# Sixth chunk mixed on VectorE, and four of sixteen diagonals of the last three chunks added in pairs ahead of TensorE

## The chip, the cores and the metric

The kernel runs on one core of one Trainium2 chip. The metric is device time in microseconds (us) of one execution; the median of three runs is given. The profile is of one execution of its own. Engines: PE is TensorE, PEld its weight loads, DVE is VectorE, ACT is ScalarE, POOL is GpSimd, SP is SyncE; SPq and POOLq are their DMA queues.

## What is computed

8,192 tokens (128 sequences of 64) of 128 numbers each. Every token attends across its own 16 heads, not across the sequence, with a causal mask over the heads; then a mixture of experts (the best 2 of 8) and a shared expert follow.

```python
x = x + tanh(g_xattn) * attention(layernorm(x), ctx)      # per token: 16x16 scores over 16 heads of 8
h = layernorm(x)
logits = h @ router_w.T + experts_bias
rw, sel = top_k(logits, 2); rw = softmax(rw)
moe = sum over the 2 chosen e of rw_e * (silu(h @ w1[e]) * (h @ w3[e])) @ w2[e]
shared = (silu(h @ sw1) * (h @ sw3)) @ sw2
x = x + tanh(g_ffn) * (moe + shared)
```

## The kernel before

The tokens go through in nine chunks, numbered 0 to 8: 4, 8, 8, 8, 8, 8, 8, 8 and 4 tiles of 128 tokens.

**Attention.** DVE multiplies query and key by diagonals of the 16x16 head matrix (`qk`, lines 841 and 846), takes the maximum and the differences (`max`, `sub`), ACT does the exponentials (`exp`), and DVE multiplies them with the values (`pv`, line 873). Diagonal g pairs head q with head q-g, so its product is (16-g)*8 columns wide per tile. PE adds the sixteen products up: a matmul with the identity adds each product into the PSUM tile `ps_o` (`SUM`, lines 1278 and 1280; the lower and the upper half of the heads apart, so diagonals 0 to 7 take two). DVE divides (`att`, line 902) and adds the input (`x1`). `pv` is a ring of six products.

**Routing.** After the second layer norm (inverse deviations `inv1` and `inv2` on POOL, lines 721 and 724) PE turns the rows (`turn`) and forms the logits, DVE picks two experts (`top`), places every row (`pos`) and keeps the table of blocks (`tab`). POOL scatters the rows to the DRAM buffer `rows_in` (`scatter`, line 746), each to its expert.

**Experts.** Work goes in units of two: 72 routed units (two blocks of 128 rows, one in one case) and 32 shared units (two tiles). A routed unit is: SP loads the blocks `xr` (line 618) and the expert's weights `wq`; PE turns the rows (`tr`, line 1318), multiplies (`upR`, line 1352), ACT and DVE gate (`sil`, `eo`, line 1053), PE multiplies down (`down`, line 1385), ACT scales by the router's weight (`yr`), and POOL scatters the rows to the DRAM buffer `ybuf` (`post`, line 754). `xr` holds 16 blocks, so block b is loaded after the post of block b-16 has landed; `yr` holds six units. From block 104 on (the first of chunk 7) DVE copies the weights from a store on the chip (`copy`, line 1064). Chunks 0 to 5 share one run of blocks, chunks 6 to 8 a second one; SP fills its open ends with zeros (`zero`) once the last table is known.

**The end of a chunk** goes two ways. In chunks 0 to 5 ACT writes the scaled shared part to `xo`, POOL adds the residual with an accumulating DMA (`res`, line 762), and two more add the experts' two results from `ybuf` (`acc`, line 771). In the chunks of `PLAIN` (before: 6 to 8) DVE writes shared part plus residual (`shared`, line 1070), SP reads the two results back into the free `pv` buffer (`back`, line 634), and DVE adds them (`mix`, lines 1077 and 1082). Then SP writes the chunk out (`result`, line 641).

**The order** on every engine is made by `planned()`: a list scheduler over all units, with a preference for each kind of work in `URG` and a window in which a later, preferred one may go first in `AHEAD`. The engines then run their lists in order.

`add` (line 881) and the lists `ADDED` and `SUMMED` (lines 75 and 76) are there before, with `ADDED` empty: an odd diagonal g that stands in it is added by DVE to diagonal g-1, and PE sums only the rest.

```python
def add(m, g):
    dve.wait_ge(s["pv"], NH * m + g + 1)
    into = tiled(diag(pv, PV, m, g - 1), n)[:, :, HD:]
    nc.vector.tensor_tensor(into, into, tiled(diag(pv, PV, m, g), n), ALU.add).then_inc(s["add"], 1)
```

Of the kernel before, what the change touches and what calls it, by code (L numbers as in the profile page):

```python
# [5 lines left out]
def gated_attention_moe(nc, x, ctx_in, g_xattn, g_ffn, router_w, experts_bias, w1, w3, w2, sw1, sw3, sw2, out):  # L6
# [47 lines left out]

    PLAIN = range(CHUNKS - 3, CHUNKS)

    SCALED = OFF[PLAIN[0]] // 2
    LATE = {c: 2 * sum(TILE[a] for a in PLAIN if a < c) for c in PLAIN}

# [69 lines left out]
    def planned():  # L129
        URG = {('sp', 'load'): -69.4, ('dve', 'ln1a'): -175.7, ('pool', 'inv1'): -83.9,  # L130
               ('dve', 'scores'): 234.7, ('act', 'ln1b'): -133.5, ('act', 'exp'): -27.1,
               ('dve', 'values'): 20.1, ('pe', 'sums'): -78.7, ('dve', 'sum'): 82.3, ('dve', 'chain'): -6.6,
               ('act', 'chain'): 41.4, ('pool', 'inv2'): -24.9, ('pe', 'chain'): -98.1, ('act', 'again'): 41.4,
               ('dve', 'tab'): -90.8, ('pool', 'scatter'): -79.9, ('pool', 'residual'): -48.4,
               ('pool', 'gather'): -125.1, ('sp', 'result'): -78.4, ('act', 'nsum'): 95.5,
               ('dve', 'slow'): -28.4, ('sp', 'zero'): -29.7, ('sp', 'back'): -10.7, ('dve', 'mix'): -5.5,
               ('sp', 'block'): -144.6, ('dve', 'copy'): -16.3, ('pe', 'turn'): -54.9, ('act', 'xrT'): -87.3,
               ('pe', 'upR'): 39.3, ('pool', 'post'): -16.9, ('pe', 'upS'): 56.1, ('act', 'sil'): -38.4,
               ('dve', 'eo'): -70.4, ('pe', 'down'): -112.1, ('act', 'yr'): -76.5, ('act', 'scaled'): -244,
               ('dve', 'xo'): -76.2}  # L140
        AHEAD = {'back': 1.5, 'block': 0.8, 'chain': 0.2, 'copy': 0.2, 'down': 0, 'eo': 0, 'exp': 0.4,
                 'gather': 0.8, 'inv1': 0.8, 'inv2': 0.8, 'ln1a': 0.2, 'ln1b': 0.4, 'post': 0.4,
                 'residual': 0.8, 'result': 1.5, 'scatter': 3, 'scores': 0.2, 'sil': 0.2, 'slow': 1.5,
                 'sum': 0.4, 'sums': 3, 'tab': 0, 'turn': 0.2, 'upR': 0, 'upS': 0, 'values': 0.2, 'xrT': 0.8}
        HOP = .15
# [28 lines left out]
        def put(engine, name, key, dur, deps):  # L174
            streams.setdefault((engine, name), []).append((key, dur, deps))
# [4 lines left out]
        for c in range(CHUNKS):  # L180
# [248 lines left out]
    with stack:  # L429
# [155 lines left out]
        def _(sp):  # L585
# [853 lines left out]
```

## Time and profile before

| | |
|---|---|
| median of three runs | 568.05 us (566.85 to 568.71) |
| the profiled execution, its own time | 571.73 us |
| its span | 570.0 us |
| PE busy | 461.5 us (81%) |
| DVE busy | 463.7 us (81%) |
| ACT busy | 343.5 us (60%) |
| POOL busy | 350.1 us (61%) |
| DMA, mean over the span | 150 GB/s, 85.51 MB |

The profiled execution is 3.68 us slower than the median; its span lies 1.73 us inside its own time. Busy time of POOL leaves out the short gap that its queue needs between two DMA issues, so 61% understates how full it is. An average over the span hides the stages: which engine is full is to be read stage by stage.

### The profile page before, as it was taken

To read this page: it belongs to the slowest core of one execution; us is meant where nothing else is said; L and a number is where in the kernel's file an instruction comes from. 1 tells how busy PE (TensorE), PEld (TensorE's weight loads), DVE (VectorE), ACT (ScalarE), POOL (GpSimd) and SP (SyncE) were. 2 spreads that over 40 slices of the span, in tenths; PEclk is the share of its full clock that TensorE was granted. 3 is DMA by queue.
4 is the path that set the end of the run, shared out by engine and by line. 5 is a ranking of instruction groups with operands and counts; after the bars stand their busy time and mean duration, and the time that the engine had idled before them with its cause. 6 is when DMAs were issued, how large, how long until landed. Compare 5 with 4: busy or idle time off the path is not lost.

```text
span 570.0 us, 11670 instructions
## 1 busy us (share of the span) xinstructions
PE 461.5 (81%) x3016; PEld 386.1 (68%) x3016; DVE 463.7 (81%) x1001; ACT 343.5 (60%) x1103; POOL 350.1 (61%) x367
## 2 busy tenths in 40 slices
PE   0255864981999999999999999999799999978760
PEld 0244442651768976987798689968699988877750
DVE  8999899999799999999999999999586337543224
ACT  4418639727885994899499759932582544433220
POOL 2100622387157778776777677887747778787471
PEclk9996885996799999999999999999799999998895
DMA  6601130016645692677168645752655565669587
GB/s 226 172 5 69 38 116 5 6 42 184 191 116 140 184 260 67 191 203 217 50 207 210 183 131 184 214 155 65 184 167 160 159 202 120 162 152 216 170 221 256
DMA packets 61024, 85.51 MB, mean 150 GB/s; under 512 B 10094, under 2 KB 35962, under 8 KB 60960
## 3 DMA queue, kind: packets, MB, share of 16 engines
q1 hardware_dynamic: 49440, 59.18, 35.6%
q0 software_dynamic: 11232, 25.58, 17.3%
q8 instruction: 27, 0.44, 0.3%
q14 instruction: 37, 0.30, 0.2%
q10 hardware_dynamic: 288, 0.00, 0.0%
HBM read 59.14 MB, written 25.71 MB: 149 GB/s over the span
## 4 chain that ended last, share of the span: by engine, by line
PE 46%; DVE 17%; POOL 12%; issue 9%; ACT 7%; DMA 5%; SPq 2%; DVEq 0%; POOLq 0%; ACTq 0%
PE ps_g L1352 14%; PE ps_y L1385 10%; PE ps_o L1280 8%; PE ps_g L1334 6%; POOL rows_in L746 6%; DVE work L841 4%; DVE work L846 4%; PE ps_o L1278 4%; POOL ybuf L754 3%; ACT xn L1129 3%; DVE pv L873 3%; POOL rstd L721 2%; PE ps_r L1318 2%; DMA ybuf<-yr,xr 2%; DMA xr<-rows_in 1%
## 5 line engine op out<-in xcount | busy, mean ns | idle before, releaser
L754 POOL DMA_INDIRECT ybuf<-yr,xr x142 | 145.0, 1021 | 72.5 <-issue 47.7
L746 POOL DMA_INDIRECT rows_in<-xn,idx x128 | 143.0, 1117 | 39.1 <-issue 38.8
L1352 PE MATMUL ps_g<-xrT,wq 128*128 128x128 f32 x1136 | 144.0, 282 | 6.6 <-ACT xrT L1223 6.3
L1352 PEld LDWEIGHTS ps_g<-xrT,wq 128*128 128x128 f32 x1136 | 136.6, 197 | 8.6 <-ACT xrT L1223 7.6
L1385 PE MATMUL ps_y<-w2s,eo 128*128 (+1 forms) x824 | 114.4, 283 | 15.9 <-issue 5.9
L1385 PEld LDWEIGHTS ps_y<-w2s,eo 128*128 128x128 f32 x824 | 105.0, 196 | 30.1 <-issue 24.9
L1053 DVE TENSOR_TENSOR eo<-sil,ps_g 128x512 f32<-128x512 f32 (+1 forms) x104 | 70.0, 674 | 50.4 <-PE ps_g L1352 36.3
L1280 PE MATMUL ps_o<-pv,ident 128*128 128x512 f32 (+9 forms) x288 | 102.2, 476 | 2.8 <-DVE pv L873 2.8
L873 DVE TENSOR_TENSOR pv<-ex,ct 128x512 f32<-128x512 f32 (+21 forms) x144 | 90.4, 651 | 7.1 <-PE ps_o L1280 5.6
L841 DVE TENSOR_TENSOR work<-xn,ct 128x512 f32<-128x512 f32 (+21 forms) x144 | 93.6, 651 | 1.4 <-issue 1.1
L846 DVE TENSOR_REDUCE work<-work 128x64 f32<-128x512 f32 (+21 forms) x144 | 92.6, 648 | 0.0
L1223 ACT COPY xrT<-ps_r 128x256 f32<-128x256 f32 (+1 forms) x72 | 26.4, 366 | 90.2 <-PE ps_r L1318 89.2
L1216 ACT ACTIVATE sil<-ps_g 128x512 f32<-128x512 f32 (+1 forms) x104 | 61.2, 591 | 27.2 <-PE ps_g L1352 14.7
L1280 PEld LDWEIGHTS ps_o<-pv,ident 128*128 128x128 f32 x288 | 51.2, 195 | 26.4 <-issue 13.8
L1334 PE MATMUL ps_g<-xnT,ws 128*128 128x256 f32 x256 | 65.7, 404 | 0.0
L721 POOL TENSOR_TENSOR rstd<-ve,mhalf 128x8 f32<-128x8 f32 (+1 forms) x18 | 30.3, 1686 | 56.6 <-ACT ve L1156 53.4
L1278 PE MATMUL ps_o<-pv,ident 128*128 128x256 f32 (+11 forms) x144 | 46.2, 404 | 18.6 <-DVE pv L873 16.9
L1129 ACT ACTIVATE xn<-x,shift,rstd 128x128 f32<-128x128 f32 x128 | 53.0, 486 | 8.2 <-POOL shift L724 8.0
L1237 ACT ACTIVATE yr<-ps_y,xr 128x128 f32<-128x128 f32 x142 | 44.5, 366 | 20.1 <-PE ps_y L1385 18.0
L1334 PEld LDWEIGHTS ps_g<-xnT,ws 128*128 128x128 f32 x256 | 49.7, 204 | 7.5 <-issue 1.4
L1278 PEld LDWEIGHTS ps_o<-pv,ident 128*128 128x128 f32 x144 | 27.2, 200 | 38.3 <-issue 32.9
L1288 PE MATMUL ps_o<-ident,xn 128*128 128x128 f32 x64 | 12.6, 332 | 29.2 <-ACT xn L1129 29.1
(129 smaller groups left out, 498.5 us busy)
## 6 DMA issues: line engine op xcount, KB each, us to landing
wq<-wall SPq DMA_DIRECT2D x104, 256.0 KB
xr<-rows_in SPq DMA_DIRECT2D x142, 65.0 KB, 2.6
xo<-ybuf POOLq DMA_DIRECT2D x10, 512.0 KB, 7.1
xt<-in_x SPq DMA_DIRECT2D x7, 512.0 KB, 5.0
ct<-in_ctx SPq DMA_DIRECT2D x7, 512.0 KB, 6.2
out<-xo SPq DMA_DIRECT2D x7, 512.0 KB
xo<-x POOLq DMA_DIRECT2D x5, 512.0 KB
ybuf<-yr,xr POOLq DMA_INDIRECT x142
```

The source lines that it names most:

```text
L746: pool.indirect_dma_start(rows_in, bass.IndirectOffsetOnAxis(ap=idx[:, c % 2, k, t:t + 1], axis=0), xn2[:, c % XN, k, t], None).then_inc(s ...
L754: pool.indirect_dma_start(ybuf, bass.IndirectOffsetOnAxis(ap=xr_i[:, BLOCK[c, r + a] % XG, D + 1:DW], axis=0), yr[:, i % YR, a], None, bou ...
L841: nc.vector.tensor_tensor(tiled(diag(prod, PR, m, g), n), xn1[:, 0:n, g * HD:], ch[:, :, 0:WIDTH[g]], ALU.mult).then_inc(s["qk"], 1)
L846: nc.vector.tensor_reduce(sc[:, 0:n, g - 1:NH, g - 1], paired(diag(prod, PR, m, g - 1), n), X, ALU.add).then_inc(s["score"], 1)
L873: nc.vector.tensor_tensor(paired(diag(pv, PV, m, g), n), ex[:, 0:n, g:NH, g].unsqueeze(3).broadcast_to([P, n, NH - g, HD]), by_head(ch)[:, ...
L1053: nc.vector.tensor_tensor(eo[:, n % 2, :, 0:w], sil[:, n % 2, :, 0:w], ps_g[n % 2][:, 1, :, 0:w], ALU.mult).then_inc(s["eo"], 1)
L1129: nc.scalar.activation(dst[:, t], src[:, c % 2, t], ACT.Identity, bias=shift[w][:, c % 2, t:t + 1], scale=rstd[w][:, c % 2, t:t + 1]).then ...
L1278: last = nc.tensor.matmul(OUT[:, 0, 0:TILE[m], g * HD:], ident[:], products[:, :, 0:split], start=(g == 0), stop=(g == SUMMED_LOW[m]))
L1280: last = nc.tensor.matmul(OUT[:, 1, 0:TILE[m], max(g * HD - HALF_D, 0):], ident[:], products[:, :, split:], start=(g == 0), stop=(g == SUM ...
L1334: last = nc.tensor.matmul(ps_g[n % 2][:, half, q % HC], ws[:, q * P:(q + 1) * P], xnT[:, c % XT, t:t + 2], start=True, stop=True)
L1352: last = nc.tensor.matmul(ps_g[n % 2][:, half, q % HC, a * P:(a + 1) * P], wq[:, b % WR, q * P:(q + 1) * P], xrT[:, i % 3, a * P:(a + 1) * P],
L1385: last = nc.tensor.matmul(ps_y[:, a * D:(a + 1) * D], eo[:, n % 2, c, a * P:(a + 1) * P], w[:, c * D:(c + 1) * D], start=(c == 0), stop=(c ...
```

## The change

1. `PLAIN` takes in chunk 5, the sixth: its residual goes in with DVE's `shared`, its `res` and its two `acc` leave POOL, and `back` and `mix` come in. Its two results are read into `ex`, the buffer of the exponentials, once chunk 8 no longer needs it.
2. In chunks 6, 7 and 8 DVE adds diagonals 1, 3, 5 and 7 to 0, 2, 4 and 6; PE sums twelve products.
3. `URG` and `AHEAD` have other numbers, so every engine's list is another one.

```diff
-    PLAIN = range(CHUNKS - 3, CHUNKS)
+    PLAIN = range(CHUNKS - 4, CHUNKS)
...
-    LATE = {c: 2 * sum(TILE[a] for a in PLAIN if a < c) for c in PLAIN}
+    LATE = {c: 2 * sum(TILE[a] for a in range(CHUNKS - 3, c)) for c in PLAIN if c >= CHUNKS - 3}
...
-    ADDED = [[] for c in range(CHUNKS)]
+    ADDED = [[1, 3, 5, 7] if c >= CHUNKS - 3 else [] for c in range(CHUNKS)]
...
-        URG = {('sp', 'load'): -69.4, ('dve', 'ln1a'): -175.7, ('pool', 'inv1'): -83.9,
+        URG = {('sp', 'load'): 8.6, ('dve', 'ln1a'): -75, ('pool', 'inv1'): -138, ('dve', 'scores'): 154.9,
...
-        AHEAD = {'back': 1.5, 'block': 0.8, 'chain': 0.2, 'copy': 0.2, 'down': 0, 'eo': 0, 'exp': 0.4,
+        AHEAD = {'back': 0.4, 'block': 3, 'chain': 0.4, 'copy': 0.2, 'down': 0.2, 'eo': 0, 'exp': 0.2,
...
-                put("sp", "back", ("back", c), 1.0, [(("post", covered(c)), 3.)] + waits(("SUM", CHUNKS - 1, SUMMED[-1][-1])))
+                put("sp", "back", ("back", c), 1.0, [(("post", covered(c)), 3.)] + waits(("SUM", CHUNKS - 1, SUMMED[-1][-1]), ("sum", CHUNKS - 1, 1)))
...
+        flat_ex = ex[:].rearrange("p t h j -> p (t h j)")
...
         def late(c, k):
             n = TILE[c]
+            if c == CHUNKS - 4:
+                return flat_ex[:, k * n * D:(k + 1) * n * D].rearrange("p (t d) -> p t d", t=n)
             return flat_pv[:, (LATE[c] + k * n) * D:(LATE[c] + (k + 1) * n) * D].rearrange("p (t d) -> p t d", t=n)
...
                 sp.wait_ge(s["o"], sums_to(CHUNKS - 1, NH))
+                if c == CHUNKS - 4:
+                    sp.wait_ge(s["sum"], 2 * CHUNKS)
```

Where the lists differ, at three places. Line numbers are those of each kernel; the new one is five lines longer from line 574 on.

On PE, the first part of chunk 7's sums, before:

```order
L1278 MATMUL ps_o<-pv,ident 128x8x56
L1280 MATMUL ps_o<-pv,ident 128x512
L1385 MATMUL ps_y<-w2s,eo 128x128 x4
L1278 MATMUL ps_o<-pv,ident 128x8x48
L1280 MATMUL ps_o<-pv,ident 128x512
L1278 MATMUL ps_o<-pv,ident 128x8x40
L1280 MATMUL ps_o<-pv,ident 128x512
L1278 MATMUL ps_o<-pv,ident 128x8x32
L1280 MATMUL ps_o<-pv,ident 128x512
```

and now:

```order
L1283 MATMUL ps_o<-pv,ident 128x512
L1285 MATMUL ps_o<-pv,ident 128x512
L1323 MATMUL ps_r<-ident,xr 128x128 x2
L1357 MATMUL ps_g<-xrT,wq 128x128 x8
...
L1283 MATMUL ps_o<-pv,ident 128x8x48
L1285 MATMUL ps_o<-pv,ident 128x512
L1390 MATMUL ps_y<-w2s,eo 128x128 x4
L1283 MATMUL ps_o<-pv,ident 128x8x32
L1285 MATMUL ps_o<-pv,ident 128x512
```

The odd diagonals (8x56 and 8x40 are 1 and 3) are gone, and expert work stands between the sums. The experts also stand further ahead: 47, 61 and 72 of the 104 units begin ahead of the first sum of chunks 6, 7 and 8 before, 50, 65 and 77 now; ahead of the last sum of chunk 8 it is 72 and 78. Up to chunk 4's sums PE's list is the same in both.

On DVE, the first products of chunk 7, before:

```order
L873 TENSOR_TENSOR pv<-ex,ct 128x896
L873 TENSOR_TENSOR pv<-ex,ct 128x832
L873 TENSOR_TENSOR pv<-ex,ct 128x768
L859 TENSOR_REDUCE sm<-ex 128x8x8
L873 TENSOR_TENSOR pv<-ex,ct 128x704
L1070 SCALAR_TENSOR_TENSOR xo<-ps_y,tg,x 128x256
L873 TENSOR_TENSOR pv<-ex,ct 128x640
```

and now:

```order
L878 TENSOR_TENSOR pv<-ex,ct 128x960
L878 TENSOR_TENSOR pv<-ex,ct 128x896
L1058 TENSOR_TENSOR eo<-sil,ps_g 128x512
L886 TENSOR_TENSOR pv<-pv 128x8x120
L1058 TENSOR_TENSOR eo<-sil,ps_g 128x512
L878 TENSOR_TENSOR pv<-ex,ct 128x832
L1058 TENSOR_TENSOR eo<-sil,ps_g 128x512
L878 TENSOR_TENSOR pv<-ex,ct 128x768
L886 TENSOR_TENSOR pv<-pv 128x8x104
```

The adds (line 886) stand two products behind the odd diagonal that they take, with gating work (line 1058) between.

On POOL, the end of the queue, before:

```order
L754 DMA ybuf<-yr,xr 16512x128 x10
L771 DMA xo<-ybuf 128x1024 x2
L754 DMA ybuf<-yr,xr 16512x128 x8
L771 DMA xo<-ybuf 128x1024
L429 UNCONDITIONAL_BRANCH
```

and now:

```order
L759 DMA ybuf<-yr,xr 16512x128 x8
L776 DMA xo<-ybuf 128x1024
L759 DMA ybuf<-yr,xr 16512x128 x8
L429 UNCONDITIONAL_BRANCH
```

One accumulating DMA of chunk 5 is gone ahead of the last eight posts and one behind them. Further up, chunk 5's `res` is gone, and posts 44 and 45 stand ahead of chunk 7's scatter now, not behind it. On SP the zero fill of the second run and chunk 5's `back` stand ahead of block 117; before, the zero fill stood behind block 118.

## Rows read from the trace of the kernel before

**Rows 1.** Windows: busy us (and instructions) of each engine by stage.

```profile
core 0: us, PE busy (x) PEld busy (x) DVE busy (x) ACT busy (x) POOL busy (x), PEclk, DMA share, GB/s
300.00:400.00 100.00, 98.04 (x666) 81.63 (x666) 97.58 (x221) 69.05 (x208) 77.13 (x75) 1.00 0.58 162
400.00:430.00 30.00, 26.83 (x206) 24.90 (x205) 20.07 (x64) 20.70 (x50) 18.81 (x19) 0.89 0.64 181
430.00:480.00 50.00, 49.04 (x365) 45.35 (x363) 24.83 (x85) 20.76 (x53) 37.96 (x44) 1.00 0.58 163
480.00:530.00 50.00, 41.38 (x333) 39.08 (x333) 23.77 (x45) 18.71 (x49) 39.39 (x39) 0.97 0.77 174
530.00:570.00 40.00, 18.42 (x135) 17.03 (x135) 11.59 (x20) 8.47 (x23) 17.19 (x17) 0.78 0.70 214
```

**Rows 2.** Groups by line, POOL: count, busy us, mean ns, idle before them.

```profile
L754 POOL DMA_INDIRECT ybuf<-yr,xr x142 | 145.0, 1021 | 72.5 <-issue 47.7 <-ACT yr L1237 23.9 <-DMA ybuf<-yr,xr 0.6
L771 POOL DMA_DIRECT2D xo<-ybuf x12 | 11.9, 1171 | 0.0
L762 POOL DMA_DIRECT2D xo<-x x6 | 6.0, 994 | 0.5 <-ACT xo L1228 0.5
```

**Rows 3.** Timeline, POOL: start us, duration us, idle before it in brackets.

```profile
416.61 1.35 POOL L754 DMA_INDIRECT ybuf<-yr,xr  x1 [0.30 <-issue]
424.06 1.02 POOL L754 DMA_INDIRECT ybuf<-yr,xr  x1 [6.10 <-issue]
```

**Rows 4.** Timeline, PE, at the turn of chunk 7 (line 1288).

```profile
406.39 1.08 PE L1288 MATMUL ps_o<-ident,xn 128*128 128x128 f32 x4 [3.15 <-ACT xn L1129]
407.26 1.91 PE L1385 MATMUL ps_y<-w2s,eo 128*128 x8
```

**Rows 5.** Timeline, PE: two routed units on end, from `tr` to `tr`.

```profile
482.65 0.38 PE L1318 MATMUL ps_r<-ident,xr 128*128 128x128 f32 x2
...
485.55 0.38 PE L1318 MATMUL ps_r<-ident,xr 128*128 128x128 f32 x2
```

**Rows 6.** Timeline, PE, chunk 7: starts of diagonals 1 and 5 and of what follows each.

```profile
376.87 0.92 PE L1278 MATMUL ps_o<-pv,ident 128*128 128x448 f32 x2
...
378.48 1.05 PE L1385 MATMUL ps_y<-w2s,eo 128*128 128x128 f32 x8
...
383.56 0.49 PE L1278 MATMUL ps_o<-pv,ident 128*128 128x192 f32 x2
...
384.75 0.39 PE L1278 MATMUL ps_o<-pv,ident 128*128 128x128 f32 x2
```

**Rows 7.** Groups by line and shape, DVE.

```profile
L873 DVE TENSOR_TENSOR pv<-ex,ct 128x960 f32<-128x960 f32 x7 | 8.0, 1144 | 0.0
L873 DVE TENSOR_TENSOR pv<-ex,ct 128x576 f32<-128x576 f32 x7 | 5.2, 745 | 0.0
L1082 DVE TENSOR_TENSOR xo<-xo,pv 128x512 f32<-128x512 f32 x4 | 2.8, 692 | 0.4
L1070 DVE SCALAR_TENSOR_TENSOR xo<-ps_y,tg,x 128x256 f32<-128x256 f32 x10 | 4.8, 477 | 3.6 <-PE ps_y L1385 3.3
L1053 DVE TENSOR_TENSOR eo<-sil,ps_g 128x512 f32<-128x512 f32 x102 | 69.2, 679 | 50.4 <-PE ps_g L1352 36.3 <-PE ps_g L1334 8.8 <-ACT sil L1216 2.9
```

**Rows 8.** Timeline, DVE: the end of chunk 8's sums, and its table of blocks.

```profile
439.32 0.42 DVE L902 TENSOR_TENSOR x<-ps_o,rs 128x256 f32<-128x256 f32 x1 [0.85 <-PE ps_o L1280]
...
478.67 0.27 DVE L998 TENSOR_SCALAR table<-gone,origin,slot 128x1 int32<-128x1 f32 x1
```

**Rows 9.** Timeline, POOL, while DVE forms chunk 7's products: one scatter, the next.

```profile
376.19 0.97 POOL L746 DMA_INDIRECT rows_in<-xn,idx  x1 [0.30 <-issue]
377.46 2.57 POOL L746 DMA_INDIRECT rows_in<-xn,idx  x1 [0.30 <-issue]
```

**Rows 10.** Timeline, the last 13 us: POOL, SP's queue.

```profile
556.93 1.01 POOL L771 DMA_DIRECT2D xo<-ybuf  x1
559.02 0.86 SPq L634 DMA_DIRECT2D pv<-ybuf  x2
562.45 4.46 SPq L641 DMA_DIRECT2D out<-xo  x4
```

More of the change, by code:

```diff
@@ L129, in planned @@
     def planned():
-        URG = {('sp', 'load'): -69.4, ('dve', 'ln1a'): -175.7, ('pool', 'inv1'): -83.9,
[L131 to L140, printed above, removed]
@@ L141, in planned @@
-        AHEAD = {'back': 1.5, 'block': 0.8, 'chain': 0.2, 'copy': 0.2, 'down': 0, 'eo': 0, 'exp': 0.4,
-                 'gather': 0.8, 'inv1': 0.8, 'inv2': 0.8, 'ln1a': 0.2, 'ln1b': 0.4, 'post': 0.4,
-                 'residual': 0.8, 'result': 1.5, 'scatter': 3, 'scores': 0.2, 'sil': 0.2, 'slow': 1.5,
-                 'sum': 0.4, 'sums': 3, 'tab': 0, 'turn': 0.2, 'upR': 0, 'upS': 0, 'values': 0.2, 'xrT': 0.8}
+        URG = {('sp', 'load'): 8.6, ('dve', 'ln1a'): -75, ('pool', 'inv1'): -138, ('dve', 'scores'): 154.9,
+               ('act', 'ln1b'): -71.1, ('act', 'exp'): -16, ('dve', 'values'): -74.4, ('pe', 'sums'): -100.7,
+               ('dve', 'sum'): 145.5, ('dve', 'chain'): -131.5, ('act', 'chain'): -8.8,
+               ('pool', 'inv2'): -12.4, ('pe', 'chain'): -153.6, ('act', 'again'): 39.2,
+               ('dve', 'tab'): -144.3, ('pool', 'scatter'): -89.2, ('pool', 'residual'): -88.3,
+               ('pool', 'gather'): -177.2, ('sp', 'result'): -76.8, ('act', 'nsum'): 151.4,
+               ('dve', 'slow'): -93.7, ('sp', 'zero'): -34, ('sp', 'back'): -1.8, ('dve', 'mix'): -128.1,
+               ('sp', 'block'): -144.4, ('dve', 'copy'): 86.6, ('pe', 'turn'): -41.7, ('act', 'xrT'): -107.7,
+               ('pe', 'upR'): 4.1, ('pool', 'post'): 74.5, ('pe', 'upS'): 79.9, ('act', 'sil'): -23.5,
+               ('dve', 'eo'): -142, ('pe', 'down'): -182.2, ('act', 'yr'): -55.6, ('act', 'scaled'): -181.9,
+               ('dve', 'xo'): -24}
@@ L145, in planned @@
+        AHEAD = {'back': 0.4, 'block': 3, 'chain': 0.4, 'copy': 0.2, 'down': 0.2, 'eo': 0, 'exp': 0.2,
+                 'gather': 0.2, 'inv1': 0.8, 'inv2': 1.5, 'ln1a': 3, 'ln1b': 1.5, 'post': 0.4, 'residual': 0,
+                 'result': 0.4, 'scatter': 0.4, 'scores': 0, 'sil': 0.2, 'slow': 0.4, 'sum': 1.5, 'sums': 0.4,
+                 'tab': 0, 'turn': 0.8, 'upR': 0.2, 'upS': 0, 'values': 0.2, 'xrT': 1.5}
         HOP = .15
```

## The prediction

> **What bounds the kernel now.** I read the windows by stage first, since the shares over the whole span hide the stages. From 300 to 400 us three engines are full at once [rows 1]: PE 98.04 of 100 us, DVE 97.58, and POOL 77.13 busy plus a gap of 0.30 us behind each of its 75 DMA issues [rows 9], so 99.6. From 430 to 480 PE is full (49.04 of 50) and POOL too (37.96 + 44 x 0.30 = 51.2), while DVE is half empty. From 480 to 530 POOL alone is full (39.39 + 39 x 0.30 = 51.1) and PE has 8.6 us free. In the last 40 us nothing is full: that is the tail of DMAs landing.
>
> Next the groups of POOL [rows 2]: 142 posts of 1.02 us, with more idle put down to its own issue gap (72.5) than to any awaited engine. Then POOL's timeline for its holes. Between 300 and 526 there is one: a post ends at 417.96 and the next starts at 424.06, behind 6.10 us [rows 3]. Its cause is on PE: the expert unit whose rows it scatters comes late, because PE stands 3.15 us at the turn of chunk 7 and then works at half clock, 1.91 us for eight matmuls [rows 4] against 1.05 us for eight of the same size [rows 6]; the granted clock of 400 to 430 is 0.89 [rows 1]. So the end of the program is set by POOL's queue of posts from 424 on, with PE close behind, and then by the tail. What delays or shortens POOL's queue counts in full. What PE saves counts only as far as it lets posts come earlier.
>
> **What is removed from PE.** An odd diagonal takes two matmuls. From the start of diagonal 1 to the next work are 1.61 us, of diagonal 5 1.19 us [rows 6]; between and beyond them I put 3 at 1.4 and 7 at 1.0. That is 5.2 us for a chunk of eight tiles, 2.6 for chunk 8, in all 13.0 us.
>
> **What is added to DVE.** No add stands in the trace. The nearest rows are the products of the same width: 960 columns 1,144 ns, 576 columns 745 ns [rows 7], so 1.04 ns a column. Adds of 960, 832, 704 and 576 columns are 1.14 + 1.01 + 0.88 + 0.75 = 3.8 us a chunk, half the columns in chunk 8 some 2.2: 9.8 us. Chunk 5's `shared` is four of 0.48, 1.9 us, in place of four scalings on ACT, which has 31 of 100 us free there [rows 1]: nothing. Six more expert units stand ahead of the last sum of chunk 8 than before, so six more `eo` of 0.68 [rows 7], 4.1 us. Together 15.8 us more ahead of chunk 8's `att`. In 300 to 430 DVE idles 2.4 + 9.9 = 12.3 us [rows 1]. If all of it is filled, `att` 8 comes 3.5 us later than 439.32 [rows 8]; if none, 15.8. Most of that idle lies at the turn of chunk 7, where DVE waits as PE does, so I let under half be filled: **+11, about 450**. `mix` of chunk 5, four of 0.69 [rows 7], 2.8 us, falls near 489, where DVE is half empty: nothing, unless its `back` is late. Then the `eo` of unit 91 and its weight copies queue behind it on DVE and PE's `down` behind those; there is no cover but the units under way on PE.
>
> **PE's line.** Behind the last sum of chunk 8 stood 32 units, now 26; of the six, five are routed. A routed unit takes 2.90 us when PE is never idle [rows 5], the shared one no more: 14.5 to 17.4, taken 16.5. PE ends at 11 - 16.5 = -5.5 us, with bounds 3.5 - 17.4 = -13.9 and 15.8 - 14.5 = +1.3. Chunk 8's table, at 478.67 [rows 8], waited for 7 routed and 5 shared units that PE did between; now 2 and 4 stand there. Five routed units at 2.90 are 14.5 us less, so the table comes at about 475 even with `att` 11 us late. Each sum of PE now waits for an add; behind it queue `down`s, then ACT's `yr`, then POOL's posts. That is why PE's saving does not simply arrive.
>
> **POOL's line.** Chunk 5's `res` is gone: 0.99 + 0.30 = -1.3 [rows 2]. One `acc` of chunk 5 ahead of the last posts: 1.17 + 0.30, taken at -1.3 as the ones near the end are 1.01 [rows 10]. The hole of 6.1 us: units stand three to five further ahead, so its post comes before POOL asks: -5.8 (0.30 remains). New waits: chunk 7's scatter behind `pos`, and chunk 8's `inv2` behind an `att` 11 us later; POOL stands there with its posts queued behind. Nothing shows their size; between 0 and the size of the hole that goes, 6, I take **+4**, nearer the upper end, as DVE is full there. Stretching: a scatter takes 0.97 us, the next one 2.57, while DVE forms products [rows 9]. The adds are more of such work; between 0 and their whole 9.8 us I take +1.5, since DVE does products or adds there all the time anyway and most of POOL's rows beside them keep 1 us. Sum: -1.3 - 1.3 - 5.8 + 4 + 1.5 = **-2.9 us**.
>
> **The tail.** Before, the second `acc` of chunk 5 is issued at 556.93, behind the last post; the results of chunks 5 to 8 go out together from 562.45 on and take 4.46 [rows 10]. Without it chunk 5's result can go earlier, and SP's queue no longer stands for it: -1 (bounds -4, if the outs no longer share their time, and +1, if the last chunk's `back` still starts when it did). SP's `back` of chunk 5 waits for chunk 8's sums, at 450, long done when it is due; block 117 queues behind it and behind the zero fill, and costs nothing while PE has units in hand.
>
> Later of the lines is POOL: -2.9, with the tail -3.9. The profiled execution took 571.73, so 567.8; the median of the runs is 3.7 lower, so **564.1 us**.
>
> **The rivals.**
> A, a larger gain. The waits I price at 4 are hidden, and nothing stretches: -1.3 - 1.3 - 5.8 - 1 = -9.4; PE's line allows it (-5.5, at best -13.9), and outs that don't share their time give 3 more. 556 to 559. For it: units stand further ahead all along. Against: DVE has no free time between 300 and 400 to be on time with. Chance 0.17.
>
> B, slower through POOL. While DVE works on two operands of its own memory, POOL's issue takes up to 1.6 us longer [rows 9]. If each add holds POOL for the whole of its time, 9.8 stands in place of 1.5: -3.9 + 8.3 = +4.4, 572.4. Against: the products read two operands as well, and most issues beside them take 1 us. Chance 0.10.
> The Trainium skill, "SBUF — State Buffer", Who interferes with whom, has such a rule: a VectorE operation with two inputs in SBUF contends with a GpSimd instruction that reads SBUF, and one of them fully blocks. By that rule the adds would give B's time; one issue in this trace that takes 2.57 us beside one of 0.97 agrees in part, as not every issue beside a product is held.
>
> C, slower through DVE. The chain of DVE through chunk 8 decides. With the waits between adds, sums and experts on top of 15.8, `att` 8 comes after 455, and chunk 8's rank and table, 14 to 16 us of PE's work behind it, come later than 478.67 less what the units ahead allow; beyond that point each us is a us at the end. At +22 it is +6, 574. For it: DVE 97.58 full for 100 us and given more. Against: the idle of 400 to 430, and expert units that stand between the sums in PE's order. Chance 0.13.
>
> D, no change. The tail swallows it: SP's blocks wait for posts to land and for the zero fill, whose place ahead of block 117 is new, and PE's free 8.6 us in 480 to 530 only grow. 566.4 to 569.7. Chance 0.12.
>
> That the change does not do what it says is out: the twelve adds and the four mixes stand in DVE's order, the odd diagonals are gone from PE's.
>
> **How the numbers follow.** Forecast 0.48, 560.5 to 566.3. About 0.3%, 1.7 us, is what a measurement of this kernel can tell from no change. Faster: the forecast and A, 0.48 + 0.17 = 0.65; same: D, 0.12; slower: B and C, 0.23. The range takes in A's 556 and D and most of B and leaves out most of C and gains beyond A: 555.5 to 572.
>
> **What would show it.** Right: no hole on POOL near 418, twelve adds of 0.5 to 1.2 us, `att` 8 near 450, chunk 8's table at 470 to 478, POOL without holes of over 4 us in all and its last post about 3 us earlier, outs of chunk 5 ahead of those of 6 to 8. Wrong: `att` 8 after 456; POOL waiting at chunk 7's scatter or chunk 8's `inv2` for more than 6 us; issues on POOL of 2 us and more at every add; PE standing at block 117 or behind `mix` 5.

## The result, and the profile after

The changed kernel takes **575.08 us** (median of five runs, 574.09 to 577.65) against 568.27 before: 1.0121 times as long, 95% interval 1.0088 to 1.0155. I had forecast 564.1, with a range of 555.5 to 572.0. The kernel became slower where I said faster, and the time lies outside the range. The profiled execution took 577.65 us, with a span of 575.8. All ratios below are of executions in the fast state alone, which leaves out one of the 12 of after_add_one_input and four of the 12 of old_then_new.

The windows by stage, of the changed kernel, as in [rows 1] and with 200 to 300 us ahead of them:

```profile
core 0: us, PE busy (x) PEld busy (x) DVE busy (x) ACT busy (x) POOL busy (x), PEclk, DMA share, GB/s
200.00:300.00 100.00, 93.43 (x623) 76.27 (x616) 91.83 (x177) 74.29 (x254) 78.38 (x71) 1.00 0.56 161
300.00:400.00 100.00, 90.26 (x651) 78.89 (x650) 89.18 (x182) 71.73 (x220) 76.61 (x72) 0.97 0.65 183
400.00:430.00 30.00, 27.80 (x189) 22.92 (x189) 28.44 (x70) 14.37 (x37) 23.67 (x24) 1.00 0.39 116
430.00:480.00 50.00, 42.56 (x311) 38.28 (x309) 35.34 (x129) 24.96 (x61) 37.68 (x42) 0.97 0.52 152
480.00:530.00 50.00, 40.24 (x314) 37.20 (x314) 25.50 (x50) 16.50 (x42) 34.12 (x34) 0.97 0.67 155
```

The first of these stretches in the kernel before:

```profile
200.00:300.00 100.00, 97.44 (x656) 80.44 (x655) 97.70 (x187) 79.74 (x272) 75.09 (x75) 1.00 0.59 171
```

From 200 to 300 us no add and no mix of chunk 5 runs (the first add starts at 327.45), and there the loss begins. POOL is busier (78.38 against 75.09) with fewer instructions (71 against 75): each takes longer. PE and DVE, full before, have 6.6 and 8.2 us free; they wait. From 300 to 400 PE and DVE lose as much again (7.8 and 8.4 us), and POOL does 72 instructions in 76.61 us, where it did 75 in 77.13.

POOL's groups by line, after, as in [rows 2]:

```profile
L759 POOL DMA_INDIRECT ybuf<-yr,xr x142 | 151.8, 1069 | 76.0 <-issue 41.4 <-ACT yr L1242 34.0 <-DMA ybuf<-yr,xr 0.3
L751 POOL DMA_INDIRECT rows_in<-xn,idx x128 | 148.1, 1157 | 38.5 <-issue 38.2 <-ACT ve L1161 0.3
L776 POOL DMA_DIRECT2D xo<-ybuf x10 | 10.2, 1200 | 0.0
L767 POOL DMA_DIRECT2D xo<-x x5 | 5.0, 1000 | 0.0
```

The 142 posts took 151.8 us, 145.0 before; the 128 scatters 148.1, 143.0 before. POOL's busy time over the span is 359.6 against 350.1 us, 9.5 more, although three DMAs of 2.7 us in all are gone. So 12.2 us are the same instructions taking longer. I call **held time** what an indirect issue takes over 0.97 us, summed over the 270 issues; counted issue by issue it is 26.7 us before and 38.5 after. Between 200 and 300 us it is 5.5 and 11.6, between 300 and 350 it is 1.5 and 6.0. POOL's last post ends at 564.54, 7.6 us later than before. Its waits did not grow: those of over 0.6 us, from 200 us on, come to 24.4 us, 24.3 before. So in these two executions POOL ends later by the longer work.

What such an issue waits for can be read off two rows. POOL, then DVE, of the changed kernel near 257 us (the DVE row groups two subtractions, the longer of which runs last):

```profile
256.34 0.98 POOL L759 DMA_INDIRECT ybuf<-yr,xr  x1 [0.30 <-issue]
257.62 1.93 POOL L759 DMA_INDIRECT ybuf<-yr,xr  x1 [0.30 <-issue]
```

```profile
256.88 1.82 DVE L859 TENSOR_TENSOR ex<-work,mx 128x512 f32<-128x512 f32 x2
```

The second post ends at 259.55, 0.85 us behind the end of the subtraction at 258.70. This is the pattern of all of them. Sorted by what DVE did 0.3 us after the issue began: beside one of the wide operations with two inputs in SBUF (products, subtractions, adds, `x1`, `mix`) 41 of 93 issues took over 1.3 us; beside anything else (reductions, gating with one input in PSUM, short routing work, nothing) none of 177. Before it was 22 of 66 and none of 204. In both kernels the held ones end 0.83 to 1.08 us behind the last such operation, most of them between 0.83 and 0.88.

Why only some are held can be read off too: what counts is the operation that runs at the moment when the issue begins. The first post above began 0.54 us ahead of the subtractions and took 0.98. Of all issues of the changed kernel, 37 of the 41 that began with more than 0.45 us of such an operation still to run were held, 4 of the 70 that began with less, and none of the 159 that began with none running; before it was 19 of 24, 3 of 66 and none of 180. (0.45 is 1.3 less the 0.85.) So the change put more issues behind the start of a long operation, 41 where it had been 24.

The places that the prediction spoke of, on POOL, after:

```profile
422.48 0.20 POOL L729 TENSOR_TENSOR shift<-nmean,rstd 128x8 f32<-128x8 f32 x1
423.19 1.11 POOL L759 DMA_INDIRECT ybuf<-yr,xr  x1 [0.51 <-issue]
424.60 0.98 POOL L759 DMA_INDIRECT ybuf<-yr,xr  x1 [0.30 <-issue]
425.89 0.98 POOL L759 DMA_INDIRECT ybuf<-yr,xr  x1 [0.31 <-issue]
...
493.64 0.98 POOL L759 DMA_INDIRECT ybuf<-yr,xr  x1 [0.30 <-issue]
499.94 0.98 POOL L759 DMA_INDIRECT ybuf<-yr,xr  x1 [5.31 <-ACT yr L1242]
```

The hole of 6.10 us at the turn of chunk 7 [rows 3] is gone, as forecast: the post that stood behind it starts at 425.89, right behind the one ahead of it. Its rows were ready at 408.34, 13.9 us earlier than before; but POOL itself came 7.6 us later there, so the post starts 1.8 us later than before. A new one of 5.31 us stands at 494.62. Its cause is on PE, around chunk 8's rank:

```profile
468.47 1.99 PE L1339 MATMUL ps_g<-xnT,ws 128*128 128x256 f32 x8
470.30 0.27 PE L1306 MATMUL ps_o<-ident,packed 128*128 128x128 f32 x1
473.61 0.19 PE L1312 MATMUL ps_o<-mask,below 128*128 128x40 bf16 x1 [3.04 <-DVE mask L932]
473.65 0.24 PE L1314 MATMUL ps_o<-mask,ones 128*128 128x32 bf16 x4
474.97 1.80 PE L1390 MATMUL ps_y<-w2s,eo 128*128 128x128 f32 x8 [1.08 <-ACT yr L1242]
```

The units that stood there before had been done earlier. From 461 to 482.7 us PE starts no routed unit's multiplication (line 1357) at all; it does shared units, whose results are not POOL's, and stands. POOL used up what `yr` held and ran dry.

Last, DVE: the adds by shape, the end of chunk 8's sums and its table, for [rows 7, 8]:

```profile
L886 DVE TENSOR_TENSOR pv<-pv 128x960 f32<-128x960 f32 x2 | 2.3, 1152 | 0.0
L886 DVE TENSOR_TENSOR pv<-pv 128x576 f32<-128x576 f32 x2 | 1.5, 748 | 0.0
```

```profile
457.64 0.42 DVE L907 TENSOR_TENSOR x<-ps_o,rs 128x256 f32<-128x256 f32 x1 [0.81 <-PE ps_o L1285]
...
478.82 0.27 DVE L1003 TENSOR_SCALAR table<-gone,origin,slot 128x1 int32<-128x1 f32 x1
```

An add costs what the product of its width costs (1,152 against 1,144 ns, 748 against 745). `att` 8 came 18.3 us later than before, the table at the same time as before.

### The profile page after: what moved, and what is told of

Its sections match the earlier page's. It is cut to its first block, busy times and chain, and to the rows that moved or that the text cites. A ratio compares the mean times of both kernels' runs of the same rounds, so it can differ in the third digit from the quotient of the medians.

```text
span 575.8 us, 11591 instructions
## 1 busy us (share of the span) xinstructions
PE 449.5 (78%) x2968; PEld 375.9 (65%) x2968; DVE 476.4 (83%) x1021; ACT 342.3 (59%) x1099; POOL 359.6 (62%) x364
## 3 DMA queue, kind: packets, MB, share of 16 engines
q1 hardware_dynamic: 49728, 60.23, 35.7%
## 4 chain that ended last, share of the span: by engine, by line
PE 30%; POOL 22%; DVE 16%; issue 15%; ACT 12%; DMA 3%; SPq 1%; POOLq 0%; DVEq 0%; ACTq 0%
PE ps_g L1357 11%; POOL rows_in L751 11%; PE ps_y L1390 8%; POOL ybuf L759 7%; PE ps_g L1339 5%; ACT xn L1134 4%; POOL rstd L726 3%; DVE work L846 3%; DVE pv L878 3%; PE ps_o L1285 3%; DVE work L851 3%; DMA ybuf<-yr,xr 2%; PE ps_r L1323 2%; ACT junk L1157 2%; ACT yr L1242 1%
## 5 line engine op out<-in xcount | busy, mean ns | idle before, releaser
L759 POOL DMA_INDIRECT ybuf<-yr,xr x142 | 151.8, 1069 | 76.0 <-issue 41.4
L751 POOL DMA_INDIRECT rows_in<-xn,idx x128 | 148.1, 1157 | 38.5 <-issue 38.2
L1390 PEld LDWEIGHTS ps_y<-w2s,eo 128*128 128x128 f32 x824 | 103.6, 194 | 42.3 <-issue 37.3
L1285 PE MATMUL ps_o<-pv,ident 128*128 128x512 f32 (+10 forms) x264 | 90.6, 466 | 5.4 <-DVE pv L878 5.4
L1221 ACT ACTIVATE sil<-ps_g 128x512 f32<-128x512 f32 (+1 forms) x104 | 61.2, 590 | 39.7 <-PE ps_g L1357 24.4
L1242 ACT ACTIVATE yr<-ps_y,xr 128x128 f32<-128x128 f32 x142 | 44.4, 364 | 35.7 <-PE ps_y L1390 31.7
L726 POOL TENSOR_TENSOR rstd<-ve,mhalf 128x8 f32<-128x8 f32 (+1 forms) x18 | 31.5, 1752 | 52.1 <-ACT ve L1161 48.2
L1285 PEld LDWEIGHTS ps_o<-pv,ident 128*128 128x128 f32 x264 | 46.2, 193 | 26.9 <-issue 12.0
L1339 PEld LDWEIGHTS ps_g<-xnT,ws 128*128 128x128 f32 x256 | 49.7, 204 | 10.2 <-DVE eo L1058 2.4
L1283 PE MATMUL ps_o<-pv,ident 128*128 128x256 f32 (+11 forms) x120 | 38.8, 405 | 20.1 <-DVE pv L878 16.9
L1283 PEld LDWEIGHTS ps_o<-pv,ident 128*128 128x128 f32 x120 | 21.4, 195 | 34.8 <-issue 31.6
L1134 ACT ACTIVATE xn<-xt,shift,rstd 128x128 f32<-128x128 f32 x60 | 24.0, 481 | 23.7 <-POOL shift L729 21.4
```

The source lines that it names most:

```text
L751: pool.indirect_dma_start(rows_in, bass.IndirectOffsetOnAxis(ap=idx[:, c % 2, k, t:t + 1], axis=0), xn2[:, c % XN, k, t], None).then_inc(s ...
L759: pool.indirect_dma_start(ybuf, bass.IndirectOffsetOnAxis(ap=xr_i[:, BLOCK[c, r + a] % XG, D + 1:DW], axis=0), yr[:, i % YR, a], None, bou ...
L1134: nc.scalar.activation(dst[:, t], src[:, c % 2, t], ACT.Identity, bias=shift[w][:, c % 2, t:t + 1], scale=rstd[w][:, c % 2, t:t + 1]).then ...
L1221: nc.scalar.activation(sil[:, n % 2, :, 0:w], ps_g[n % 2][:, 0, :, 0:w], ACT.Silu).then_inc(s["sil"], 1)
L1285: last = nc.tensor.matmul(OUT[:, 1, 0:TILE[m], max(g * HD - HALF_D, 0):], ident[:], products[:, :, split:], start=(g == 0), stop=(g == SUM ...
L1339: last = nc.tensor.matmul(ps_g[n % 2][:, half, q % HC], ws[:, q * P:(q + 1) * P], xnT[:, c % XT, t:t + 2], start=True, stop=True)
```

## The experiments

The verdicts, as ratios to the kernel before on the same chip. That kernel's own median moved between 567.2 and 568.9 from one series of runs to the next, so ratios are compared rather than times.

| kernel | us | ratio | 95% interval | held time, us |
|---|---|---|---|---|
| the change | 575.1 | 1.0121 | 1.0088 to 1.0155 | 38.5 |
| orders_only | 580.0 | 1.0200 | 1.0144 to 1.0255 | 36.5 |
| adds_only | 581.4 | 1.0239 | 1.0188 to 1.0291 | 33.9 |
| mix_only | 577.8 | 1.0186 | 1.0131 to 1.0241 | 30.0 |
| both_old_orders | 578.2 | 1.0206 | 1.0152 to 1.0259 | 36.2 |
| mix_kept_lists | 563.5 | 0.9923 | 0.9896 to 0.9950 | 30.3 |
| adds_kept_lists | 575.6 | 1.0138 | 1.0101 to 1.0175 | 29.8 |
| all_kept_lists | 571.7 | 1.0070 | 1.0047 to 1.0092 | 29.7 |
| after_without_adds | 581.0 | 1.0222 | 1.0182 to 1.0262 | 36.0 |
| before_one_input | 559.4 | 0.9790 | 0.9738 to 0.9841 | 10.2 |
| after_one_input | 562.3 | 0.9841 | 0.9788 to 0.9894 | 12.8 |
| downs_first | 569.9 | 1.0038 | 1.0000 to 1.0076 | 35.7 |
| adds_in_two | 568.4 | 0.9965 | 0.9934 to 0.9996 | 33.5 |
| add_one_input | 566.7 | 0.9988 | 0.9966 to 1.0010 | 26.7 |
| adds_dropped | 565.3 | 0.9943 | 0.9914 to 0.9972 | 28.9 |
| after_add_one_input | 573.0 | 1.0099 | 1.0068 to 1.0131 | 37.4 |
| old_then_new | 567.7 | 0.9964 | 0.9924 to 1.0004 | 29.9 |

### The three edits one by one, planned anew

```diff
 orders_only:      before, with the new URG and AHEAD
 adds_only:        before, with
+    ADDED = [[1, 3, 5, 7] if c >= CHUNKS - 3 else [] for c in range(CHUNKS)]
 mix_only:         after, with the old URG and AHEAD and
+    ADDED = [[] for c in range(CHUNKS)]
 both_old_orders:  after, with the old URG and AHEAD
```

> The kernel before with the new numbers in URG and AHEAD alone: chunk 5 stays with POOL, no adds. Theory 1 (the new orders put POOL's issues beside DVE's products and subtractions, which hold them, and that was most of the loss): the time over 0.97 us of POOL's indirect issues from 200 to 350 us grows from 7.0 us to about 15, scatter 3 starts near 216 as after, and the time is 572 to 577. Theory 2 (the adds make DVE late): 566 to 569, no more stretched issues than before. Theory 3 (chunk 5's mix costs it): 566 to 569 too.

> The kernel before with the twelve adds alone, the old numbers in URG and AHEAD, so the planner makes its lists by the old preferences. Theory 1 (new orders): 562 to 568, PE's 13 us come in part, POOL's stretch stays under 32 us in all against 26.7 before. Theory 2 (the adds make DVE late): 572 to 577, chunk 8's att after 450. Theory 3 (chunk 5's mix): as theory 1.

> Chunk 5 mixed on DVE alone, old numbers in URG and AHEAD, no adds. Theory 1 (new orders): 564 to 568, since POOL loses three issues, 4 us. Theory 2 (the adds): the same. Theory 3 (chunk 5's mix and its read-back make the end late): 572 to 577, with DVE or SP waiting at chunk 5's read-back.

> Adds and chunk 5's mix, with the old numbers in URG and AHEAD. Theory 1 (new orders): 560 to 567, POOL's stretch under 32 us in all. Theory 2 (adds) or 3 (mix): 572 to 578, as with the new numbers.

All four were slower than before, by 10.6 to 14.1 us, and by the medians slower than the whole change (by the intervals that is clear for adds_only alone). Theory 1 held for orders_only, with more than I said: held time of 17.8 us from 200 to 350, and 580 us, where I had said 572 to 577. It fell for the other three: they have the old numbers and lose as much. Theory 2 fell with adds_only too, since `att` 8 came at 444.75 there, not after 450. What they share is that the planner ran anew, on another set of units or, in orders_only, with other numbers. In mix_only that shows as one hole on POOL:

```profile
475.66 1.92 POOL L776 DMA_DIRECT2D xo<-ybuf  x2
490.76 1.05 POOL L759 DMA_INDIRECT ybuf<-yr,xr  x1 [13.17 <-ACT yr L1242]
```

It stands ahead of chunk 8's rank, which PE reached at 494.43 there. In the other three held time grew by 7 to 10 us, nearly as in the change. So these four tell nothing about what an add or a mix costs by itself. The edits had to be measured in lists that do not move.

### The edits in the lists of before

The lists are made as before, and only then edited.

```diff
 adds_kept_lists
     ORDER, SEQ = planned()
+    (ADDED, SUMMED and SUMMED_LOW of chunks 6 to 8 set as in the change)
+    ORDER["pe"] = [u for u in ORDER["pe"] if not (u[0] == "SUM" and u[2] in ADDED[u[1]])]
+    ORDER["dve"] = [v for u in ORDER["dve"] for v in
+                    ((u, ("add", u[1], u[2] - 1)) if u[0] == "pv" and u[2] - 1 in ADDED[u[1]] else (u,))]
 mix_kept_lists
     ORDER, SEQ = planned()
+    PLAIN = range(CHUNKS - 4, CHUNKS)
+    ORDER["pool"] = [u for u in ORDER["pool"] if u[0] not in ("res", "acc") or u[1] != CHUNKS - 4]
+    ORDER["sp"] = [v for u in ORDER["sp"] for v in ((u, ("back", CHUNKS - 4)) if u == ("zero", 1) else (u,))]
+    (chunk 5's xo from ACT's list to DVE's, behind the next eo; its mix ahead of eo 91)
 all_kept_lists: both
 after_without_adds: the same way back, in the lists of the change
+    ORDER["dve"] = [u for u in ORDER["dve"] if u[0] != "add"]
```

> The lists of before, kept as they are on every engine, but for the twelve adds (each right behind the product that follows the odd one, on DVE) and the sums that they replace (gone from PE). Theory L (the loss is in how the planner's lists fall, not in the adds): 564 to 571, no chunk's sums over 5 us later than before. Rival A (the adds themselves cost, DVE being full): 573 to 579, chunk 7's sums end 8 us or more later than 391.0 and chunk 8's later than 447.

> The lists of before with chunk 5 mixed on DVE alone: its res and two acc out of POOL's list, its shared behind the next eo on DVE, its back behind the zero fill, its mix ahead of eo 91, all else in place. Theory L: 563 to 568, POOL's last post 2 to 4 us earlier than 554.3. Rival M (read-back and mix delay the end): 572 or more, with a hole on POOL or DVE near 490.

> Both of these edits in the lists of before. Theory L: 561 to 570, faster than the changed kernel (575) by 5 or more. Rivals A and M: 573 to 580.

> The changed kernel's lists kept as they are, but the adds taken out of DVE's and the odd sums put back into PE's, each behind its even neighbour. Theory L: 573 to 581, since the lists stay; PE's 13 us come back on it and DVE's 9.8 go. Rival A (the adds cost): 565 to 570.

The two edits have opposite signs. **Chunk 5's mix alone is faster than both kernels**: 563.5 us, 0.9923, as theory L said; rival M fell. POOL in it, at the place of [rows 3]:

```profile
415.97 0.98 POOL L768 DMA_INDIRECT ybuf<-yr,xr  x1 [0.30 <-issue]
419.59 0.97 POOL L768 DMA_INDIRECT ybuf<-yr,xr  x1 [2.64 <-ACT yr L1251]
```

The hole shrank from 6.10 to 2.64, and POOL's last post ended at 550.02 against 556.97: 3.5 us from the hole, the rest from two DMAs less ahead of that post and shorter holes at the end. (The two traced executions lie 10.3 us apart, the medians 4.2, so these pieces are larger than what the medians show.) **The adds alone cost 1.4%**, 7.9 us, and 1.5% on top of the mix: by the time rival A, not theory L. Of A's signs one came: chunk 7's `att` ended 11.7 us later (403.97 against 392.29), chunk 8's only 3.3 (443.05 against 439.75). Yet in the lists of the change, taking the adds out costs another 1.0%. There they pay, in lists that were made for them; what makes those lists slow is not the adds.

Where the adds cost in the lists of before, first PE, then POOL, of adds_kept_lists:

```profile
321.23 2.04 PE L1285 MATMUL ps_o<-pv,ident 128*128 128x512 f32 x2 [4.14 <-DVE passed L1032]
323.06 1.91 PE L1287 MATMUL ps_o<-pv,ident 128*128 128x512 f32 x2
324.77 1.91 PE L1392 MATMUL ps_y<-w2s,eo 128*128 x8
...
329.11 1.02 PE L1287 MATMUL ps_o<-pv,ident 128*128 128x512 f32 x2
```

```profile
319.89 0.97 POOL L753 DMA_INDIRECT rows_in<-xn,idx  x1 [0.30 <-issue]
329.36 1.67 POOL L728 TENSOR_TENSOR rstd<-ve,mhalf 128x8 f32<-128x8 f32 x1 [8.49 <-ACT ve L1163]
```

Chunk 6's first sum waited for its add, PE stood 4.14 us, and the next 5 us ran at half clock, granted 0.50 (1.2 GHz) from 321.2 to 326.5 (1.91 for two matmuls that take 1.02 at 329). The row names `passed`, a step of the table on which this sum does not wait; the add of diagonal 1 ended at 321.08, 0.15 us ahead of the sum. A `down` was queued behind the sum, ACT's `yr` behind the `down`, and in ACT's list the work for `inv1` of chunk 7 behind the `yr`: POOL stood 8.49 us where it had stood 1.5. That is the chain that I had named for the adds ("behind it queue `down`s, then ACT's `yr`, then POOL's posts"), but at POOL's `rstd` and in lists that are not the change's.

### Take away the two inputs

```diff
 before_one_input, after_one_input
-    nc.vector.tensor_tensor(tiled(diag(prod, PR, m, g), n), xn1[:, 0:n, g * HD:], ch[:, :, 0:WIDTH[g]], ALU.mult)
+    nc.vector.tensor_reduce(tiled(diag(prod, PR, m, g), n), xn1[:, 0:n, g * HD:].unsqueeze(3), X, ALU.add)
-    nc.vector.tensor_tensor(paired(diag(pv, PV, m, g), n), ex[...], by_head(ch)[:, :, 0:NH - g, :], ALU.mult)
+    nc.vector.tensor_reduce(paired(diag(pv, PV, m, g), n), by_head(ch)[:, :, 0:NH - g, :].unsqueeze(4), X, ALU.add)
```

> The kernel before with the products of query and key and of weights and values replaced by operations of DVE with one input and the same output (a reduction over an axis of length one); the softmax's weights and the keys are left out of the computation, all else stays. Theory H (POOL's indirect issues are held while DVE works on two inputs of its own memory): the time of these issues over 0.97 us falls from 26.7 us in all to under 10, and the kernel takes 548 to 562 against 568. Rival (the long issues come from something else, such as the DMA queues): they stay at 20 us or more and the time within 4 us of 568.

> The changed kernel with the same replacement. Theory H, and that the hold is what makes the changed kernel slower: the issues' time over 0.97 us falls from 38.5 us to under 12 (the twelve adds and the subtractions still have two inputs), and the kernel is no more than 3 us slower than the kernel before with the same replacement. Theory W (the hold is there, but the changed lists' waits on PE cost it by themselves): the issues get as short, and it stays 5 to 9 us slower.

The semaphore updates at the ends of these lines are left out here. The kernels leave out the keys and the softmax's weights, so they compute something else, with as many issues. The replacement takes the same time on DVE, product by product. One width of DVE's and POOL's two groups, of before_one_input:

```profile
L873 DVE TENSOR_REDUCE pv<-ct 128x960 f32<-128x960 f32 x7 | 8.0, 1140 | 0.0
```

```profile
L754 POOL DMA_INDIRECT ybuf<-yr,xr x142 | 144.9, 1020 | 70.2 <-issue 45.2 <-ACT yr L1236 24.0 <-DMA ybuf<-yr,xr 0.6
L746 POOL DMA_INDIRECT rows_in<-xn,idx x128 | 126.3, 987 | 39.8 <-issue 39.5 <-DVE ve L815 0.3
```

A scatter takes 987 ns instead of 1,117. Held time fell from 26.7 to 10.2 us before and from 38.5 to 12.8 after, as theory H said, though 10.2 and 12.8 lie a little above my bounds; no issue beside a reduction was held. The times fell by 2.1% and 2.8%, and the two kernels were then 0.5% apart (2.9 us) where they had been 1.2% (6.8 us). So the hold is real, and with these products it costs the one kernel some 2%, the other near 3%. How much of the change's loss it makes is less sure: by the medians 4 of the 7 us, but with four executions of each kernel the two intervals together leave the 0.5% uncertain by 0.7 to either side. It lies just within theory H's 3 us and below theory W's 5 to 9, and neither is ruled out.

### What an add costs through

```diff
 downs_first: all_kept_lists, and on PE
+    for c in (CHUNKS - 3, CHUNKS - 2):
+        lead = [u for u in ORDER["pe"] if u != ("SUM", c, 0)]
+        lead.insert(lead.index(("SUM", c, 2)), ("SUM", c, 0))
+        ORDER["pe"] = lead
 adds_in_two: all_kept_lists with adds in chunks 7 and 8 only
 add_one_input (from downs_first), after_add_one_input (from the change)
-    nc.vector.tensor_tensor(into, into, tiled(diag(pv, PV, m, g), n), ALU.add)
+    nc.vector.tensor_reduce(into, tiled(diag(pv, PV, m, g), n).unsqueeze(3), X, ALU.add)
 adds_dropped: downs_first with no add, PE waiting for the products alone
```

> Both edits in the lists of before, as in the earlier run at 571.7, but on PE the first sum of chunks 6 and 7 stands behind the two downs that followed it. Theory Q (an add costs by what is queued on PE behind the sum that waits for it): the wait of 4 us no longer holds the downs, ACT's yr and POOL's inv1 7, POOL's hole of 8.5 us near 321 falls under 4, and the time is 564 to 568. Rival D (the 9.8 us of DVE's time cost it): 570 to 573 as before.

> Chunk 5's mix and adds in chunks 7 and 8 alone, in the lists of before. Theory Q: chunk 6's stop of PE is gone, 562 to 567, about as the mix alone (563.5). Rival D: two thirds of the adds' 8 us stay, 568 to 570.

> The kernel of the run at 569.9 (both edits, lists of before, downs first) with each add replaced by an operation of DVE with one input of the same width and place (it writes the odd product over the even one, so the even products 0, 2, 4, 6 of chunks 6 to 8 are left out). Theory H (the adds cost by holding POOL): 563 to 566, POOL's time over 0.97 us back near 30. Rival D (they cost by DVE's time and PE's waits): 568 to 571.

> The same kernel with no add at all, PE summing the twelve products as they are (the odd products 1, 3, 5, 7 of chunks 6 to 8 are left out of the sums). It keeps PE's relief of 13 us and nothing of the price. Theory H and rival D both: 559 to 564, less than the mix alone (563.5), by what PE's relief is worth; if it stays at 563 or more, that relief is worth nothing here, POOL being the bound.

> The changed kernel with each add replaced by the operation with one input (the even products 0, 2, 4, 6 of chunks 6 to 8 are left out). Theory H: 570 to 573 against 575. Rival D: 574 to 577.

The two kernels with the one-input add leave out the even products 0 to 6 of chunks 6 to 8, adds_dropped the odd ones 1 to 7.

In downs_first the hole did go, but the time hardly did: 1.0038 against 1.0070. What POOL no longer waited for it now lost beside DVE's work. POOL at the same place:

```profile
321.40 3.46 POOL L746 TENSOR_TENSOR rstd<-ve,mhalf 128x8 f32<-128x8 f32 x1 [0.17 <-ACT ve L1181]
324.94 1.13 POOL L749 TENSOR_TENSOR shift<-nmean,rstd 128x8 f32<-128x8 f32 x1
326.26 3.22 POOL L771 DMA_INDIRECT rows_in<-xn,idx  x1 [0.18 <-issue]
```

`rstd` took 3.46 us instead of 1.67, a scatter 3.22 instead of 0.97; held time rose from 29.7 to 35.7. Theory Q was right on the hole and wrong on the time. Adds in two chunks only cost 0.4% over the mix alone, 2.4 us. The 568.4 us lie in rival D's range, but the kernel before took 568.9 on that chip; D's two thirds of 8 us would be 5.5, so it is theory Q's figure that the ratio is near: most of what the adds cost came with chunk 6's four.

Then the price can be taken apart, step by step, from 1.0070 (all_kept_lists) down to 0.9923 (the mix alone): 0.3% for what queues behind the sum that waits (downs_first), 0.5% for the add's two inputs (add_one_input, held time back to 26.7), 0.45% for DVE's time and PE's wait for it (adds_dropped), and a last 0.2% when the odd products go back onto PE, as sums of its own. The two middle steps stand out of the noise by a little; the 0.3 and the 0.2% do not. That last step is the surprise of the series: with PE relieved of 13 us and nothing paid for it the kernel takes 565.3 us, no less than the 563.5 without that relief. I had expected 559 to 564. **In these lists, where POOL sets the end, PE's 13 us are worth nothing that can be measured.** In the lists of the change, the add's two inputs make 0.2% with overlapping intervals: not settled.

### Where in the lists the loss arises

```diff
 old_then_new
+            URG, AHEAD = OLD if free.get("pe", 0.) < 300 else NEW
```

> The changed kernel, planned with the old URG and AHEAD until 300 us of the planner's clock and the new ones from there. The lists up to chunk 4's scatter are then those of before. If the loss ahead of 300 us (POOL's post 20 at 305.1 against 300.8) stays to the end: 570 to 572. If it doesn't matter, or new lists behind it lose as much: 574 to 580.

With both edits, and the new numbers only from 300 us of the planner's clock on, the time is that of before: 0.9964 (0.9924 to 1.0004), and 567.7 against 567.3 us by the medians of all executions. That is 1.1 to 1.6% less than the change, the whole loss, and less than either range that I had given. Its first two windows:

```profile
200.00:300.00 100.00, 96.77 (x649) 79.91 (x649) 97.13 (x186) 79.08 (x270) 74.67 (x74) 1.00 0.58 168
300.00:400.00 100.00, 90.35 (x640) 78.12 (x640) 92.50 (x187) 69.08 (x206) 78.53 (x73) 0.97 0.58 163
```

PE and DVE are full again to 300 us, POOL does 74 instructions in 74.67 us, and the held time there is 4.5 us, 11.6 in the change. The lists behind 300 us differ from the change's as well, so not all of the gain belongs to the part ahead of it; that the loss ahead of it need not be is shown. Nor is that part the only place to lose: both_old_orders, with the old numbers throughout, has 5.8 us of held time from 200 to 300, as before, and is 2.1% slower.

## Why the prediction was wrong

- **The step that failed: "Stretching: ... between 0 and their whole 9.8 us I take +1.5".** Held time grew by 11.8 us, and 10.6 of them arose between 200 and 350 us. I tied the stretch to the adds, and there the price was near: four issues were held beside an add, 1.8 us in all. What I left out is that POOL's issues meet the other operations with two inputs at new times as well, since every list had moved. I noted that PE's list is the same up to chunk 4's sums and let that stand for the rest. POOL's list differs from chunk 2 on (chunk 3's scatter stands behind two posts more, one unit's), and that scatter's first issue began at 216.76 instead of 213.26. A whole part of the change, the new numbers ahead of 300 us, was costed at nothing without naming what hides it. With 11.8 in place of 1.5 the sum would have been +6.4, near the +6.8 measured; as the other terms missed both ways, that nearness is partly luck.
- **The hole of 6.1 us, -5.8**: right at its place, and given back. I took units that stand further ahead as a gain alone; they were the cover for chunk 8's routing, and without them POOL ran dry for 5.31 us. Both ends of the new order had to be priced.
- **New waits, +4**: chunk 7's scatter waited for nothing over 0.6 us, chunk 8's `inv2` for 0.64. The term has nothing to show for it; POOL's waits lay elsewhere, and in sum were those of before.
- **`att` 8 at about 450, bounds 3.5 to 15.8 us**: it came 18.3 us later, beyond the bound. DVE's added work was sized right (9.8 us of adds, as forecast), but none of the idle time that I let it fill was filled: from 300 to 430 us DVE is busy 117.6 us in both kernels, and from 200 to 400 it idled 19.0 us now against 4.7 before, waiting.
- **PE ends 5.5 us earlier**: PE's busy time fell by 12.0 us (461.5 to 449.5), near the 13.0 forecast, but PE ended at 560.43, 8.1 us later than before. I had written that PE's saving counts only as far as posts come earlier; by adds_dropped that is nothing.
- **`res` and `acc` gone, and the tail -1**: right in sign. The mix in kept lists gives 0.8%, 4.2 us. The tail behind the last post shrank by 1.8 us (7.6 later at POOL, 5.8 at the span's end).
- **The rivals.** B gave 572.4 by the mechanism that made POOL's work longer, DVE with two inputs holding POOL; it named the wrong instructions (the adds; it was mostly the products and subtractions, met by POOL at other times). I gave it 0.10 because "most issues beside them take 1 us"; that is so for half to two thirds of them, and the rest made 16 of the 26.7 us of held time before the change already. C's late `att` 8 came true, but not its mechanism: the table was not late, because the units between had been moved ahead of it. That C's 574 lies near the measured time is luck. A and D did not occur.
- **Two readings of rows**, neither of which moves the forecast: of POOL's 75 instructions from 300 to 400 us 65 are DMA issues, so with its gaps it is full to 96.6 us, not 99.6 (from 430 to 480 us 38 of 44, so 49.4 of 50); and the 72.5 us of [rows 2] are all the idle time before posts, of which 47.7 are the issue gap.
- The Trainium skill, "SBUF — State Buffer", Who interferes with whom, states that a VectorE operation with two inputs in SBUF contends with a GpSimd instruction that reads SBUF, and that one of them blocks until the other is done. I had written that the trace agrees in part. The runs agree better where one goes by the moment of issue: 37 of 41 issues held that began with such an operation under way and more than 0.45 us of it left, none of 159 that began with none, the held ones ending some 0.85 us behind DVE's operation. The same section says that a reduction never contends, which before_one_input bears out.

Left open: how much of the 6.8 us the hold makes (the medians of the one-input kernels give 4, their intervals leave from nothing to all of it), how the rest divides, and what the adds' two inputs cost in the change's own lists. Held time alone does not set the time: downs_first has 35.7 us of it and is 0.4% slower than before, as POOL waited less there (17.7 us in waits of over 0.6, from 200 us on, against 24.3).

## What to carry to other kernels

When a change alters what a planner plans, first put the edit into the old lists by hand: here the two edits measured -0.8% and +1.4%, while the five lists that were planned anew from the start, the change's among them, were 1.2 to 2.4% slower and hid both. Price a moved order from the first place where any queue differs, not from where the new work begins. Where POOL issues indirect DMAs without a pause, count them against DVE's operations with two SBUF inputs; in this kernel the products alone make 2% of the time. With operations of one input that came back, in a kernel that leaves part of the work out. An input in PSUM or issues beside reductions should do the same, as none of those was held, but neither was run as a remedy. Relief for an engine beside the one that sets the end was worth nothing measurable here, and its price was paid.

## What the runs showed that I had not expected

- The hold of POOL is decided when the issue begins: it takes 0.97 to 1.0 us, or ends some 0.85 us behind the wide operation with two inputs that was then running, whichever is later, with few exceptions. Plain DMAs of POOL (`res`, `acc`) beside operations with two inputs took 0.96 to 1.01 us, seven of seven in the kernel before; only the indirect ones, and POOL's own arithmetic (`rstd` 3.46 us instead of 1.67), were held.
- Mending a wait on POOL can cost as much as it gives: downs_first took the hole of all_kept_lists (8.49 us too) away and got 6 us more of held time, as the queue then ran beside DVE's products.
- A reduction over an axis of length one moves 960 columns in 1,140 ns, the product of the same width in 1,144.
